# A fused decoder layer: the order of the lead-up, the place of the feed-forward choice, and the engine that scales the last block's norms

## What was changed

In the lead-up VectorE does the first two operations of the choice and three gate picks of block 0 ahead of clearing `q_heads`, where it did them behind it. The DMA queue sends the score maxima of block 0 ahead of the second half of `w_out` and of the first `x_tok`. The fourth tile of block 0's attention accumulates in `ps_hid[0]` where it used a region of `ps_at`, so it no longer waits for the first three tiles to be read. Keys and queries of block 2 go to `ps_pf` and `ps_moe`, in another order among the scores of block 1; the first expert matmul no longer waits for their low parts. `choose_ffn` moves from the lead-up into slots 4 and 5 of step 0, `sum_ffn` from slots 4 and 6 to 7 and 9. In step 15 the norm work of block 14 sits three slots later. In step 16 VectorE scales both norms of block 15 tile by tile, where ScalarE did it, and the transposes wait for one tile at a time.

```diff
-SETUP_BIAS, SETUP_MAX, SETUP_IN, SETUP_OUT, SETUP_END = 1, 3, 12, 14, 18
+SETUP_MAX, SETUP_BIAS, SETUP_IN, SETUP_OUT, SETUP_END = 2, 3, 12, 14, 18
...
+        self.lag = 3 if t == NB - 1 else 0
...
# DMA queue, lead-up
-                for n in range(2, 4):
-                    load_w(n, w_out)
+                load_w(2, w_out)
+                send_max(0)
+                load_w(3, w_out)
                 sp.dma_start(xtok[:, 0, :, :], x_tok[0]).then_inc(ld_xtok[0], 16)
-                send_max(0)
...
# ScalarE, lead-up
-                high(ps_hid[0], kh, bks, pe_k, k_out, 2, kh_done)
+                high(ps_pf, kh, bks, pe_k, k_out, 2, kh_done)
                 scale_out(0, 0, x1[:, 0, :, :])
                 x1_high(0, 0)
-                high(ps_hid[1], qh, bqs, pe_q, q_out, 2, qh_done)
+                high(ps_moe, qh, bqs, pe_q, q_out, 2, qh_done)
...
# VectorE, lead-up
+                dve.wait_ge(s_rows, 16)
+                dve.wait_ge(s_pick, 1)
+                choose_first()
+                for n in range(PICKV):
+                    pick_expert(at(-2), PICKP + n)
                 nc.vector.memset(q_heads[0:ROWS, :, :, :], 0.0).then_inc(s_zero, 1)
                 low(ps_hid[0], kl, kh, bks, kh_done, 1, kl_done)
                 low(ps_hid[1], ql, qh, bqs, qh_done, 1, ql_done)
-                for n in range(PICKV):
-                    pick_expert(at(-2), PICKP + n)
                 dve.wait_ge(s_rest, 16)
                 dve.wait_ge(s_setp, SETUP_P)
                 bias()
-                choose_first()
...
                 normalise(s, 0)
-                normalise(s, 1)
+                dve.wait_ge(otok_done, 1)
+                normalise(s, 1, ps_hid[0])
...
-                low(ps_hid[0], kl, kh, bks, kh_done, 2, kl_done)
-                choose_ffn()
+                low(ps_pf, kl, kh, bks, kh_done, 2, kl_done)
                 x1_low(0, 0)
                 for j in range(6, 8):
                     maximum(1, j)
-                low(ps_hid[1], ql, qh, bqs, qh_done, 2, ql_done)
+                low(ps_moe, ql, qh, bqs, qh_done, 2, ql_done)
...
# VectorE, steps
-                    if s.fixed == 0 and c in (4, 6):
-                        sum_ffn(c // 2 - 2)
+                    if s.fixed == 0 and c in (4, 5, 7, 9):
+                        {4: lambda: choose_ffn(0), 5: lambda: choose_ffn(1), 7: lambda: sum_ffn(0), 9: lambda: sum_ffn(1)}[c]()
...
+                    if s.t == NB and c == X2_SLOT:
+                        scale_last(1, x2)
...
+                    if s.t == NB and c == Y_SLOT:
+                        scale_last(2, y)
...
+            def scale_last(n, dst):
+
+                dve.wait_ge(ln_shifted[n], NB)
+                for j in range(NT):
+                    nc.vector.tensor_scalar(dst[:, j, :], ln_x[:, n, j, :], ln_rs[:, n, j:j + 1], ln_shift[:, n, j:j + 1],
+                                            ALU.mult, ALU.add).then_inc(last_tile[n - 1], 1)
...
# TensorE
                 if s.fixed == 0:
                     pe.wait_ge(s_set, SETUP_IN)
-                    pe.wait_ge(kl_done, 3)
-                    pe.wait_ge(ql_done, 3)
...
-                if j == 3:
+                if j == 3 and s.t >= 0:
                     pe.wait_ge(otok_done, 2 * s.ab + 1)
...
-                        tiles_t(ps_pf, lambda j: x2[:, j, :], pe_x2t)
-                    if s.finish and c == FFN_SLOT:
+                        if s.t < NB:
+                            tiles_t(ps_pf, lambda j: x2[:, j, :], pe_x2t)
+                        else:
+                            for j in range(NT):
+                                pe.wait_ge(last_tile[0], j + 1)
+                                last = nc.tensor.transpose(ps_pf[:, P * j:P * (j + 1)], x2[:, j, :], ident)
+                            last.then_inc(pe_x2t, 1)
+                    if s.finish and c == FFN_SLOT + s.lag:
...
-                weigh(s, 3)
+                weigh(s, 3, ps_hid[0])
...
                 values(1)
-                pe.wait_ge(kl_done, 2)
-                keys(2, 0, ps_hid[0])
-                for j in range(2, 6):
-                    score(1, 1, j)
+                score(1, 1, 2)
+                score(1, 1, 3)
+                pe.wait_ge(vals_done, 2)
+                keys(2, 0, ps_pf)
+                score(1, 1, 4)
+                score(1, 1, 5)
+                pe.wait_ge(rows_done, 1)
+                asks(2, 0, ps_moe)
                 pe.wait_ge(ln_out[0], 1)
                 tiles_t(ps_at, lambda j: x1[:, 0, j, :], pe_x1t)
-                pe.wait_ge(ql_done, 2)
-                asks(2, 0, ps_hid[1])
```

More of the change, by code:

```diff
@@ L242, in decoder_layer @@
         s_setp = sem("s_setp")
-        s_zero = sem("s_zero")
+        s_zero, s_pick = sem("s_zero"), sem("s_pick")
         s_sett = sem("s_sett")
@@ L286, in decoder_layer @@
         pe_x2t, x2t_done, x2b_done, pe_ffn = sem("pe_x2t"), sem("x2t_done"), sem("x2b_done"), sem("pe_ffn")
+        last_tile = [sem("last_tile1"), sem("last_tile2")]
         stored = sem("stored")
@@ L447, in step @@
                 if s.finish:
-                    sp.wait_ge(ln_out[2], s.fb + 1)
+                    if s.t < NB:
+                        sp.wait_ge(ln_out[2], s.fb + 1)
+                    else:
+                        sp.wait_ge(last_tile[1], NT)
                     sp.dma_start(out[s.fb], y).then_inc(stored, 16)
@@ L541, in step @@
                         rstd(1, s.fb)
-                    if s.finish and c == X2B_SLOT:
-                        pool.wait_ge(ln_out[1], s.fb + 1)
+                    if s.finish and c == X2B_SLOT + s.lag:
+                        if s.t < NB:
+                            pool.wait_ge(ln_out[1], s.fb + 1)
+                        else:
+                            pool.wait_ge(last_tile[0], NT)
                         if due(s.fb):
@@ L556, in step @@
                             last_sum(s)
-                    if s.finish and c == RSTD2_SLOT:
+                    if s.finish and c == RSTD2_SLOT + s.lag:
                         rstd(2, s.fb)
@@ L654, in step @@
                         keep_vals(s)
-                    if s.finish and c == X2_SLOT:
+                    if s.finish and s.t < NB and c == X2_SLOT + s.lag:
                         scale_out(1, s.fb, x2)
-                    if s.finish and c == X2T_SLOT:
+                    if s.finish and c == X2T_SLOT + s.lag:
                         act.wait_ge(pe_x2t, s.fb + 1)
@@ L665, in step @@
                         out_turned(s.ab)
-                    if s.finish and c == Y_SLOT:
+                    if s.finish and s.t < NB and c == Y_SLOT:
                         scale_out(2, s.fb, y)
@@ L723, in _ @@
         def _(dve):
-            nc.vector.memset(pick[:], 0.0)
+            nc.vector.memset(pick[:], 0.0).then_inc(s_pick, 1)
             nc.vector.memset(k_heads[0:ROWS, :, :, :], 0.0).then_inc(s_zero, 1)
@@ L761, in choose_last, with choose_ffn @@
                 did(nc.vector.tensor_scalar(choice[:, 10, :], iota, pick[:, 4:5], None, ALU.is_equal))
-            def choose_ffn():
+            def choose_ffn(n):
                 dve.wait_ge(s_ffw, 32)
-                for n in range(2):
-                    part = ff_all[:, 4 * n:4 * n + 4, :]
-                    did(nc.vector.tensor_tensor(part, part, choice[:, 10, 4 * n:4 * n + 4].unsqueeze(2).broadcast_to([P, 4, 2 * D]), ALU.mult))
+                part = ff_all[:, 4 * n:4 * n + 4, :]
+                did(nc.vector.tensor_tensor(part, part, choice[:, 10, 4 * n:4 * n + 4].unsqueeze(2).broadcast_to([P, 4, 2 * D]), ALU.mult))
             def sum_ffn(n):
@@ L787, in maximum, with normalise @@
                                         ALU.max).then_inc(max_done, 1)
-            def normalise(s, n):
+            def normalise(s, n, bank=ps_at):
                 first, tiles = REGIONS * n, (REGIONS, NT - REGIONS)[n]
                 dve.wait_ge(pe_pv, NT * s.ab + first + tiles)
-                acc = ps_at[:, 0:tiles * H // 2 * VH].rearrange("p (j m b x) -> p j m b x", j=tiles, b=2, x=HD + 1)
+                acc = bank[:, 0:tiles * H // 2 * VH].rearrange("p (j m b x) -> p j m b x", j=tiles, b=2, x=HD + 1)
                 nc.vector.reciprocal(rden[:, 0:tiles], acc[:, :, :, :, HD]).then_inc(rden_done, 1)
@@ L840, in step @@
                         dve.wait_ge(ln_stat[1], s.fb + 1)
-                    if s.finish and c == VAR2_SLOT:
+                    if s.finish and c == VAR2_SLOT + s.lag:
                         dve.wait_ge(ln_stat[2], s.fb + 1)
@@ L879, in step @@
                             normalise(s, n)
-                    if s.finish and c == SUM_SLOT:
+                    if s.t == NB and c == X2_SLOT:
+                        scale_last(1, x2)
+                    if s.finish and c == SUM_SLOT + s.lag:
                         dve.wait_ge(pe_ffn, s.fb + 1)
@@ L886, in step @@
                                                 x2b[:], ALU.add).then_inc(ln_sum[2], 1)
-                    if s.finish and c == STAT_SLOT:
```

(11 more changed lines are left out.)

## The program it belongs to

```python
x = layernorm(x + attn(x))      # 16 heads of 8, ALiBi bias per key, softmax over 64 keys
h = relu(einsum('edi,bsi->bsed', proj_in, x))               # 8 experts, 128 -> 256
o = einsum('eid,bsed->bsei', proj_out, h)                   # 256 -> 128
gate = einsum('bks,bkse->bse', ctx_512, one_hot(itok, 8))   # 64 picks for every token
x = layernorm(x + einsum('bsei,bse->bsi', o, gate))
idx = argmax(log_softmax(logits) - log(-log(u)))
x = layernorm(x + x @ W[idx] + b[idx])
```

## Where the time went without the edit

| what | before |
|---|---|
| time, median of 3 runs (lowest to highest) | 701.19 us (700.25 to 702.46) |
| the profiled execution: its own time, its span | 702.94 us, 701.1 us |
| mean granted TensorE clock in it | 0.957 |
| busy: PE, DVE, ACT, POOL | 648.0, 558.9, 400.7, 529.0 us |
| first expert matmul of step 0 starts | 62.22 us |
| last expert matmul of step 15 ends | 681.91 us |

### Its profile

The page is one execution under the profiler, slowest core; times in us unless marked ns, Lnnn a source line. Parts: engine busy times, 40 slices in busy tenths (PEclk is TensorE's granted clock), DMA queues, the critical chain, the costliest instruction groups (busy, mean ns, idle before and its releaser), DMA issues.

```text
span 701.1 us, 15223 instructions
## 1 busy us (share of the span) xinstructions
PE 648.0 (92%) x5442; PEld 491.7 (70%) x5442; DVE 558.9 (80%) x1237; ACT 400.7 (57%) x750; POOL 529.0 (75%) x616
## 2 busy tenths in 40 slices
PE   4586999999999999999999999999999999999881
PEld 2264677777777878777777778777777778777651
DVE  6847887969879797969879797969878797967752
ACT  3524457483856667483846667483756667484542
POOL 6653758889798878888798878888798878845542
PEclk9557999999999999999999999999999999999995
DMA  6994535244433626244443526244433625021000
GB/s 191 260 253 127 181 104 197 86 137 145 147 144 120 201 90 210 88 132 147 150 145 122 199 90 215 83 147 144 138 144 114 206 91 190 11 94 46 16 15 15
DMA packets 55914, 93.49 MB, mean 133 GB/s; under 512 B 5400, under 2 KB 43160, under 8 KB 53784
## 3 DMA queue, kind: packets, MB, share of 16 engines
q1 hardware_dynamic: 55840, 92.53, 41.0%
HBM read 74.95 MB, written 17.04 MB: 131 GB/s over the span
## 4 chain that ended last, share of the span: by engine, by line
PE 43%; DVE 32%; POOL 11%; issue 10%; ACT 2%; DMA 1%; DVEq 0%; SPq 0%; POOLq 0%; ACTq 0%
DVE hid L853 9%; PE ps_moe L995 6%; DVE hid_l L833 5%; PE ps_moe L998 5%; PE ps_moe L996 4%; DVE o_tok L803 4%; PE ps_hid L975 4%; PE ps_hid L977 4%; POOL hid_l L505 4%; PE ps_hid L976 4%; DVE ln_st L819 3%; POOL ln_rs L470 3%; PE ps_at L1004 3%; DVE smax L785 2%; PE ps_soft L1025 2%
## 5 line engine op out<-in xcount | busy, mean ns | idle before, releaser
L853 DVE SCALAR_TENSOR_TENSOR hid<-ps_hid,gates 128x512 f32<-128x512 f32 x256 | 175.7, 686 | 97.6 <-POOL hid_l L505 72.3
L634 ACT ACTIVATE hid_h<-hid 128x512 fp32r<-128x512 f32 x256 | 160.8, 630 | 160.7 <-DVE hid L853 158.8
L505 POOL TENSOR_TENSOR hid_l<-hid,hid_h 128x512 fp32r<-128x512 f32 x128 | 165.4, 1292 | 82.1 <-ACT hid_h L634 52.5
L995 PE MATMUL ps_moe<-hid_h,wout_h 128*128 128x512 f32 x256 | 115.1, 450 | 0.0
L975 PE MATMUL ps_hid<-x1h,win_h 128*128 128x512 f32 x256 | 109.2, 427 | 5.5 <-issue 4.6
L998 PE MATMUL ps_moe<-hid_l,wout_h 128*128 128x512 f32 x256 | 103.0, 402 | 2.2 <-DVE hid_l L833 1.2
L977 PE MATMUL ps_hid<-x1l,win_h 128*128 128x512 f32 x256 | 101.4, 396 | 0.0
L976 PE MATMUL ps_hid<-x1h,win_l 128*128 128x512 f32 x256 | 101.3, 396 | 0.0
L996 PE MATMUL ps_moe<-hid_h,wout_l 128*128 128x512 f32 x256 | 100.1, 391 | 0.0
L833 DVE TENSOR_TENSOR hid_l<-hid,hid_h 128x512 fp32r<-128x512 f32 x128 | 98.9, 772 | 0.5 <-ACT hid_h L634 0.2
L489 POOL TENSOR_TENSOR picked<-picked 128x1024 f32<-128x1024 f32 (+4 forms) x80 | 86.2, 1077 | 4.7 <-DVE picked L813 0.8
(11 more groups left out here) (114 smaller groups left out, 1035.1 us busy)
## 6 DMA issues: line engine op xcount, KB each, us to landing
gates<-gate_dram SPq DMA_DIRECT2D x16, 2048.0 KB, 7.5
k_heads<-k_dram SPq DMA_DIRECT2D x64, 96.0 KB
q_stack<-q_dram SPq DMA_DIRECT2D x16, 384.0 KB, 3.5
k_stack<-k_dram SPq DMA_DIRECT2D x16, 384.0 KB, 3.6
q_heads<-q_dram SPq DMA_DIRECT2D x64, 96.0 KB
xt<-in_x_t SPq DMA_DIRECT2D x16, 256.0 KB, 3.3
k_dram<-k_parts SPq DMA_DIRECT2D x16, 256.0 KB, 2.0
q_dram<-q_parts SPq DMA_DIRECT2D x16, 256.0 KB, 2.0
```

Source lines behind the costliest of these rows:

```text
L505: nc.gpsimd.tensor_tensor(hid_l[:, c % HB, :], hid[:, c % HB, :], hid_h[:, c % HP, :].bitcast(F32), ALU.subtract).then_inc(low_odd, 1)
L634: nc.scalar.activation(hid_h[:, c % HP, :], hid[:, c % HB, :], ACT.Copy).then_inc(high_done, 1)
L853: nc.vector.scalar_tensor_tensor(out=hid[:, c % HB, :], in0=ps_hid[c % 2][:], scalar=0.0, in1=gates[:, s.eu, c // 2, :], op0=ALU.max, op1= ...
L995: nc.tensor.matmul(ps_moe[:], wout_h[:, w], hid_h[:, c % HP, :], start=(c == 0), stop=False)
```

## Expected

The prediction took the lead-up to be bound by a chain of waits through single operations. Its sum was -7.2 (lead-up) + 3.3 (step 0) - 2.3 (end) = -6.2 us, so 695.0 us, between 691.0 and 699.0.

## Measured

The edit cost 1.1% of the run time.

The changed kernel takes 709.39 us (median of 5 runs, 708.17 to 710.37); the kernel before took 702.46 us beside it (700.25 to 704.40). The ratio is 1.0106, with a 95% interval of 1.0086 to 1.0126: slower by 1.1%, where faster by 0.9% was forecast. The profiled execution took 710.37 us, with a span of 708.6 us and a mean granted clock of 0.956.

A forecast was written before the change was run, and what follows sets the result against it.

The forecast's parts named there:

- Lead-up: Before step 0: shortening the chain of waits brings the first expert matmul 7.2 us earlier.
- The maxima of block 0: Lead-up: score maxima took 3.66 us to land behind 0.75 MB of other loads; sent ahead, they give back 2.0 us.
- The fourth tile of the attention: Lead-up: in another bank its matmuls run while the first three tiles are read, gaining 2.0 us.
- Block 2's keys, behind the copy of the values: Lead-up: the keys wait for that copy out of the same bank, pushing back x1's scaling; charged 1.4 us.
- Masking and the wait for block 2's queries: Lead-up: 2.58 us of VectorE masking and a 2.06 us wait of the first expert matmul leave the chain: 4.6 us.
- steps 1 to 14 keep their work: Main loop: the change touches only the lead-up, step 0 and the last two steps, so these steps cost nothing.
- strongest way to a slower kernel: Lead-up gains only 2.0 us with data in flight; later sums hold back block 1's gates 4.0 us: 704.2 us; slower 0.05.
- VectorE's added work in step 0: Step 0: two masking operations, 2.58 us, and both sums, 2.01 us each, in its dense half; charged 3.3 us.
- The last block: End of kernel: VectorE instead of ScalarE scales both norms, gaining 1.5 us and 0.8 us, together 2.3 us.
- Scaling and transposes together: Last block, first norm: faster VectorE scaling, with the transposes overlapping the first scaling, gains 1.5 us.
- the second scaling: Last block, second norm: scaling on VectorE instead of ScalarE gains 0.8 us.
- The later slots in step 15: Step 15: counted as nothing, since GpSimd's share of the loop stays.

## Review

### Why the prediction was wrong

The main cause of the slowdown: TensorE waits twice, 5.2 us in step 0 and 5.0 us in step 1, for the score maxima of the next block, because the DMA queue issues in its program's order and the moved feed-forward choice and the earlier start put slow entries ahead of them. The forecast's sum had no term for either wait. With both put in order (the masking of the feed-forward's matrices in slot 4 of step 0 and their sums in slots 5 and 6, and block 1's maxima sent ahead of reading back block 2's queries) the two waits all but went and the kernel took 697.49 us, against 709.39 us as changed and 701.7 us before.

- **Lead-up, 7.2 us forecast: 7.4 us measured, in part by luck.** VectorE's first expert product in step 0 moved from 63.88 to 56.46, but two terms missed and cancelled. The maxima of block 0 land 2.2 us after their issue where they took 3.66: 1.5 us (2.0 forecast). Another 1.5 us, for which the forecast had no term, came from VectorE: its maxima no longer stand behind a 2.07 us operation of the choice and start at 17.61, not 19.12. The fourth tile of the attention is done 2.0 us earlier still, as forecast, but TensorE then waits 2.12 us for block 1's keys, and only 0.6 us is left. Block 2's keys, behind the copy of the values, cost 0.7 us (1.4 forecast). Masking and the wait for block 2's queries left the path and gave 4.5 us (4.6 forecast).
- **The step that failed: "steps 1 to 14 keep their work", with only VectorE's work charged to step 0.** The forecast gave steps 1 to 14 no cost and step 0 3.3 us; step 0 lost 9.2 us and step 1 6.4 us. Their work stayed, their waits didn't. The last feed-forward sum moved from slot 6 to 9 and releases the 2 MB of block 1's gates at 93.1 us instead of 80.9. Behind them and four reads of query heads in the queue, the keys of block 3 take 8.35 us to land where they took 2.0, the queries follow late, and the maxima of block 2 behind them go out at 111.3 instead of 105.95. Step 1 got 6.4 us longer: 5.0 us of waiting; the rest falls, as we read it, in the 6.6 us after it, with TensorE at a mean granted clock of 0.66. Issuing block 3's keys ahead of block 1's gates in the queue, with VectorE untouched, took this wait away and gave 705.63 us. The forecast's strongest way to a slower kernel saw that the sums hold back block 1's gates, but priced it at 4.0 us as gates that come late for their own use; VectorE did not wait for them in the changed kernel, and what stood behind them in the queue came late.
- **The step's other half: the early start met loads in flight, also in step 0.** The prediction named data still in flight only in its unlikely case, as a smaller gain in the lead-up. VectorE had block 1's maxima ready at 58.6 us, but the queue was waiting until 61.7 for block 2's queries to be written before it sent them. The keys of block 2, issued at 53.1 us while the matrices for the choice were still coming in, had taken 3.5 us (2.0 before); the queries then went out right behind the reading back of those keys and took 4.2 us (2.0 before). TensorE stood for 5.2 us, and between the fourth and the fifth expert product 5.1 us of the 7.4 were gone. Sending block 1's maxima ahead of reading back block 2's queries brought both waits to about 2 us in the profiled run and the median to 704.15 us, with single runs from 700.48 to 709.42.
- **VectorE's added work in step 0, 3.3 us forecast: 2.9 us at most.** From the fifth expert product to the end of step 0 the changed kernel takes 4.2 us longer than before (36.4 against 32.2 us), but this holds the lower clock behind the first wait too. With the masking in slot 4, the sums in slots 5 and 6 and both waits gone, step 0 as a whole is 2.9 us longer than before. With the masking back in the lead-up it is still 1.5 us longer, so by this comparison the masking costs 1.3 us; what makes the other 1.5 us is open.
- **The last block, 2.3 us forecast: 1.6 us measured.** VectorE scales four tiles in 1.11 us, and not in the 0.87 us that its statistics take. Scaling and transposes together gained 1.2 us (1.5 forecast), the second scaling 0.5 us (0.8 forecast).
- **The later slots in step 15, forecast as nothing: 1.2 us lost.** Step 15 grew from 28.4 to 29.6 us, and by as much in all five further kernels that were run, which kept these slots. The trace shows GpSimd idle for 3.1 us for the scaled norm, with its part of the expert loop behind that in its program, and VectorE idle for 3.5 us for that part. A run with only these slots put back was not made, so this is read from the traces alone.

With the choice put back into the lead-up and its sums in slots 4 and 6 the kernel took 700.85 us, the same as before within 0.2% (0.9984 to 1.0013). So the slowdown came with the move of the choice and the earlier start that it allows (putting the choice back also took back 4.0 of the 7.4 us of early start). It came by the queue and not by the amount of VectorE's work: the kernel that gives VectorE the same work in step 0 in earlier slots, and sends the maxima first, is 0.5% faster than before (0.9946, 0.9931 to 0.9962). A kernel with both waits taken away by the queue's order alone, VectorE's slots untouched, was not run.

### What to carry to other kernels

Moving a computation later also moves whatever waits for its end, and where that is a DMA in a shared in-order queue, everything issued behind it: before moving it, list the queue's entries behind the wait and what each is needed for. When a lead-up is shortened, check for each of the next transfers whether the queue can send it at the new time. The waits of the issuing engine show that; busy times did not, as TensorE and VectorE were busy for 648.0 and 558.9 us before and 650.0 and 558.0 us after. And put a small transfer that TensorE waits for ahead of waits for other blocks.

### What the runs showed of the hardware that was not expected

- A write of 384 KB to HBM in two transfers landed 2.0 us after the second issue on a free queue (kernel before), and 8.35 us after it behind a 2 MB broadcast and four reads of 96 KB (changed kernel).
- After standing for 5.0 us, TensorE ran at a granted clock of 0.66 on average for 6.6 us: at 0.50 (1.2 GHz) in the first 3.6 us, with matmuls of 512 columns 0.43 us apart, and later at 1.00 (2.4 GHz), 0.23 us apart. With block 3's keys issued ahead of block 1's gates, without that wait, the same stretch had a granted clock of 1.00.
- Scaling a 128x128 f32 tile with two per-partition scalars took VectorE 0.28 us (1.11 us for four) and ScalarE 0.41 us (1.65 us for four).
